# Preactivated double convolution, one image after another: two averaging products merged, a third one narrowed

## The edit

The statistics of x and the squares of x1 now lie in one tile, `stats`, with the same spacing of the columns. One product (`means`) at the end of step j = 4 averages the means of the next x and the squares of x1 of the image before, 64 columns in one; the separate product of the x1 squares at the head of j = 4 is gone. The squares of x have a tile of 32 columns, of which 16 are set by VectorE and 16 stay zero; their product reads 32 columns instead of 128. VectorE writes the squares of x1 with a stride of 3 elements into `stats`, and reads the averaged ones from another place of the bank, at j = 5 as before. One small memset is added at the start.

```diff
-        stat_x = sb("stat_x", [P, C // 2, 6])
+        stats = sb("stats", [P, 2, C // 2, 6])
+        stat_x, squared_1 = stats[:, 0], stats[:, 1]
+        both = stats.rearrange("p n c (two k) -> p k n (c two)", two=2)[:, 1]
...
-        squared = sb("squared", [P, P])
+        squared = sb("squared", [P, C])
...
+            pool.memset(squared_1, 0.0).then_inc(s_const, 1)
...
-            def x_mean(nb):
-                pe.wait_ge(s_bnx, C // 2 * (nb + 1))
-                wait(pe, s_xq, nb)
-                pe.matmul(ps_st[:, 0:C], avg[:, :], stat_x[:, :, :].rearrange("p c (two k) -> p k c two", two=2)[:, 1],
-                          start=True, stop=True).then_inc(s_xm, 1)
+            def means(b):
+                if exists(b + 1, B):
+                    pe.wait_ge(s_bnx, C // 2 * (b + 2))
+                    wait(pe, s_xq, b + 1)
+                if exists(b - 1, B):
+                    pe.wait_ge(s_ys, YS * (b - 1) + 4)
+                pe.matmul(ps_st[:, 0:2 * C], avg[:, :], both, start=True, stop=True).then_inc(s_j, 1)
 
             def x_var(nb):
                 pe.wait_ge(s_xs, XS * nb + 4)
-                pe.matmul(ps_st[:, 192:192 + P], avg[:, :], squared[:, :], start=True, stop=True).then_inc(s_xm, 1)
+                pe.matmul(ps_st[:, 4 * C:5 * C], avg[:, :], squared[:, :], start=True, stop=True).then_inc(s_xm, 1)
...
-                if exists(b - 1, B) and j == 4:
-                    if isinstance(b, int) and b == WMAX:
-                        pe.wait_ge(s_wm, 4)
-                    pe.wait_ge(s_ys, YS * (b - 1) + 4)
-                    pe.matmul(ps_st[:, 2 * C:2 * C + P], avg[:, :], squared[:, :], start=True, stop=True).then_inc(s_ym, 1)
...
-                if exists(nb, B):
-                    if j == 4:
-                        if isinstance(b, int) and b == WMAX:
-                            pe.wait_ge(s_wm, 4)
-                        x_mean(nb)
+                if j == 4:
+                    if isinstance(b, int) and b == WMAX:
+                        pe.wait_ge(s_wm, 4)
+                    means(b)
...
-                        squares(ps_st[:, C:], s_ym, s_ys, YS * pb, 2 * pb + 1, mean_1[:, :], dev, stat_1[:, 1 - e, :, :], squared)
+                        squares(ps_st[:, 2 * C:], s_ym, s_ys, YS * pb, pb + 1, mean_1[:, :], dev, stat_1[:, 1 - e, :, :],
+                                squared_1.rearrange("p c (two k) -> p k c two", two=2)[:, 1])
...
-                    dve.wait_ge(s_ym, 2 * pb + 2)
-                    dve.tensor_tensor(pick_1[:, 1, :], ps_st[:, 2 * C:3 * C], mask, ALU.mult).then_inc(s_ys, 1)
+                    dve.wait_ge(s_j, pb + 3)
+                    dve.tensor_tensor(pick_1[:, 1, :], ps_st[:, C:2 * C], mask, ALU.mult).then_inc(s_ys, 1)
```

More of the change, by code:

```diff
@@ L259, in build @@
         s_xm = sem("x_norm_product")
+        s_j = sem("x_mean_and_x1_squares_product")
         s_xq = sem("x_std")
@@ L320, in build @@
         AVG = 2 * P
-        NCONST = 5
+        NCONST = 6
         def x_oct(b, t):
@@ L575, in _ @@
                 if i == NB - 5:
-                    x_mean(0)
+                    means(-1)
                 if i == NB - 3:
@@ L643, in step @@
                         pe.wait_ge(s_xq, min(b + 1, B) if isinstance(b, int) else b + 1)
-                        pe.matmul(ps_st[:, C:2 * C], avg[:, :],
+                        pe.matmul(ps_st[:, 2 * C:3 * C], avg[:, :],
                                   stat_1[:, 1 - e, :, :].rearrange("p c (two k) -> p k c two", two=2)[:, 1],
@@ L760, in x_std @@
             def x_std(nb):
-                act.wait_ge(s_xm, 2 * nb + 2)
-                act.activation(std_x[:, :], ps_st[:, 192:192 + C], ACT.Sqrt, bias=eps[:, 0:1],
+                act.wait_ge(s_xm, nb + 1)
+                act.activation(std_x[:, :], ps_st[:, 4 * C:5 * C], ACT.Sqrt, bias=eps[:, 0:1],
                                scale=AVG / NPIX).then_inc(s_xq, 1)
@@ L958, in squares @@
                 dve.wait_ge(st, base + 3)
-                dve.tensor_tensor(total[:, :].rearrange("p (c two) -> p c two", two=2)[:, 0:C // 2], dev2[:, 1], pairs[:, 2],
+                dve.tensor_tensor(total, dev2[:, 1], pairs[:, 2],
                                   ALU.add).then_inc(st, 1)
             def x_squares(nb, e):
-                squares(ps_st, s_xm, s_xs, XS * nb, 2 * nb + 1, mean_x[:, e, :], dev, stat_x[:, :, :], squared)
+                squares(ps_st, s_j, s_xs, XS * nb, nb + 1, mean_x[:, e, :], dev, stat_x,
+                        squared.rearrange("p (c two) -> p c two", two=2))
             def x_scale(nb, e):
```

## What the kernel has to compute

```python
# 'L0_conv_weight': 9x9 Gaussian, one filter per channel
# 'L1_conv_weight_real', '_imag': (32, 32, 32, 32), input channel, output channel, mode, mode
x = x + _L0_conv_ref(_gn(x), L0_conv_weight)      # depthwise, edges padded by repetition
x = x + _L1_conv_ref(_gn(x), w_real, w_imag)      # rfft2, 32 x 32 modes mixed over channels, irfft2

def _gn(v, G=32, eps=1e-05):                      # G = number of channels
    B_, C_, H_, W_ = v.shape
    g = v.reshape(B_, G, C_ // G, H_, W_)
    m = jnp.mean(g, axis=(2, 3, 4), keepdims=True)
    s = jnp.var(g, axis=(2, 3, 4), keepdims=True)
    return ((g - m) / jnp.sqrt(s + eps)).reshape(v.shape)
```

## The kernel as it stood

| | |
|---|---|
| runs | 696.3, 698.58, 698.97 us |
| profiled execution | 697.97 us, span 696.3 us |
| granted TensorE clock over the span | 0.967 |
| TensorE matmuls (PE) busy | 623.2 us, 90%, 7539 instructions |
| TensorE weight loads (PEld) busy | 560.0 us |
| VectorE (DVE) busy | 527.4 us, 76% |
| ScalarE (ACT) busy | 444.7 us, 64% |
| GpSimd (POOL) busy | 248.8 us, 36% |
| chain that ended last, by engine | PE 61%, DMA 15%, DVE 14%, ACT 3%, issue 3% |

### Its profile

The page is one execution under the profiler, slowest core; times in us unless marked ns, Lnnn a source line. Parts: engine busy times, 40 slices in busy tenths (PEclk is TensorE's granted clock), DMA queues, the critical chain, the costliest instruction groups (busy, mean ns, idle before and its releaser), DMA issues.

```text
span 696.3 us, 21441 instructions
## 1 busy us (share of the span) xinstructions
PE 623.2 (90%) x7539; PEld 560.0 (80%) x7539; DVE 527.4 (76%) x1317; ACT 444.7 (64%) x1026; POOL 248.8 (36%) x449
## 2 busy tenths in 40 slices
PE   5999999999999999999999998479999999888850
PEld 3698988989999999999999997268888887777740
DVE  5488999997998988998998765588876765555540
ACT  3865765755877887787787574269996664444430
POOL 0000412421431541540451342765634554444440
PEclk9999999999999999999999999569999999999995
DMA  9299999856655665655655332000007999999999
GB/s 249 75 268 248 263 245 250 228 147 171 176 159 161 173 174 153 174 161 169 172 158 164 115 98 78 5 3 4 4 5 116 205 206 206 206 206 207 206 206 166
DMA packets 161094, 111.08 MB, mean 160 GB/s; under 512 B 5001, under 2 KB 144393, under 8 KB 161033
## 3 DMA queue, kind: packets, MB, share of 16 engines
q1 hardware_dynamic: 143625, 76.70, 40.1%
q0 software_dynamic: 17408, 33.56, 26.6%
HBM read 43.13 MB, written 67.11 MB: 158 GB/s over the span
## 4 chain that ended last, share of the span: by engine, by line
PE 61%; DMA 15%; DVE 14%; ACT 3%; issue 3%; SPq 1%; POOL 0%; POOLq 0%; DVEq 0%; ACTq 0%
PE bank L589 14%; PE bank L607 14%; DMA out_dram<-wall 13%; PE bank L628 13%; PE bank L719 5%; PE bank L553 5%; PE bank L674 3%; DVE arena L1086 3%; PE bank L708 2%; DVE wall L1060 2%; ACT arena L771 2%; DVE stat_x L944 2%; DVE arena L1088 2%; DVE arena L1020 1%; DVE stat L1025 1%
## 5 line engine op out<-in xcount | busy, mean ns | idle before, releaser
L794 ACT ACTIVATE arena<-bank,bias_x,rstd_x 128x128 f32<-128x128 f32 x512 | 193.3, 462 | 85.1 <-PE bank L589 82.6
L589 PE MATMUL bank<-arena 128*128 128x128 f32 x1024 | 141.9, 282 | 0.9 <-ACT arena L771 0.9
L607 PE MATMUL bank<-arena 128*128 128x128 f32 x1024 | 135.4, 275 | 0.8 <-ACT arena L794 0.8
L628 PE MATMUL bank<-t,arena 128*128 128x64 f32 x1024 | 129.7, 270 | 0.8 <-ACT arena L786 0.6
L628 PEld LDWEIGHTS bank<-t,arena 128*128 128x128 f32 x1024 | 124.5, 192 | 2.4 <-issue 1.3
L589 PEld LDWEIGHTS bank<-arena 128*128 128x128 f32 x1024 | 124.5, 192 | 1.8 <-ACT arena L771 1.0
L607 PEld LDWEIGHTS bank<-arena 128*128 128x128 f32 x1024 | 124.6, 192 | 1.0 <-ACT arena L794 1.0
L1020 DVE TENSOR_TENSOR arena<-arena,bank 128x512 f32<-128x512 f32 x128 | 87.4, 682 | 36.4 <-PE bank L607 35.0
L365 POOL TENSOR_TENSOR mstage<-mstage,dc 32x1 f32<-32x1 f32 x15 | 2.7, 182 | 303.3 <-ACT mstage L827 303.3
L719 PE MATMUL bank<-wall,t 128*64 128x256 f16 x1536 | 96.0, 275 | 15.1 <-DVE wall L1128 15.1
L514 POOL DMA_DIRECT2D out_dram<-wall x64 | 77.1, 1205 | 84.1 <-DVE wall L1134 78.2
(11 more groups left out here) (109 smaller groups left out, 704.2 us busy)
## 6 DMA issues: line engine op xcount, KB each, us to landing
arena<-in_x_dram SPq DMA_DIRECT2D x64, 512.0 KB, 4.3
out_dram<-arena SPq DMA_DIRECT2D x128, 256.0 KB, 2.5
out_dram<-wall POOLq DMA_DIRECT2D x64, 512.0 KB, 18.8
wall<-in_w_real_dram SPq DMA_DIRECT2D x16, 256.0 KB, 4.1
wall<-in_w_imag_dram SPq DMA_DIRECT2D x16, 256.0 KB, 4.4
arena<-in_tables_band_dram SPq DMA_DIRECT2D x1, 711.0 KB, 5.2
t<-in_tables_dram SPq DMA_DIRECT2D x1, 256.0 KB, 6.0
t<-in_tables_dram SPq DMA_DIRECT2D x1, 176.0 KB, 2.4
```

The lines of the kernel that those rows point to most:

```text
L589: mm = pe.matmul(ps_1[j % 2][:, q * P:(q + 1) * P], xs[:, e, c, :], tband[:, 0, c, :], start=True, stop=True)
L607: mm = pe.matmul(ps_2[k][:, q * W:(q + 1) * W], v[:, k, q, :], tband[:, 1, Q * jk + q, :], start=True, stop=True)
L628: mm = pe.matmul(ps_f1[:, q * 2 * MODES:(q + 1) * 2 * MODES], x1[:, (j - FL) % 4, q, :], fh, start=True, stop=True)
L794: ac = act.activation(v[:, j % 2, q, :], ps_1[j % 2][:, q * P:(q + 1) * P], ACT.Identity, bias=bias_x[:, e, c:c + 1], scale=rstd_x[:, e, c ...
```

## Timing with the edit

Change in run time: -0.66%.

The changed kernel takes 691.68 us (median of 9 runs) against 695.92 us for the kernel before (9 runs, the three of the table among them). The ratio is 0.9934 with a 95% interval from 0.9913 to 0.9954: 4.6 us less, give or take 1.4. One run of the changed kernel at 3312.68 us, a disturbed one, is left out of the ratio. The profiled execution took 691.46 us with a span of 689.8 us.

The account below looks back on a forecast made before the run. TensorE, busy 49.82 of 50 us, was taken to bound the image loop. Gains of 5.2 (15 images at 0.35) + 1.0 (loop end) + 0.5 (early images) = 6.7 us, less 0.7 for new waits, gave 692.6 us, range 689.5 to 696.5.

Parts of the forecast that it names:

- a product costs its place in TensorE's order: Image loop: removing the x1 squares product frees its place in TensorE's order, 0.22 us per image, over 15 images.
- the x1 squares move behind two convolution products: Image loop: the wait for the squares moves behind two conv products, row modes and mode product, more than 3 us later.
- narrowing from 128 to 32 columns would save 0.13 us per product: Variance product of x, each image: 32 columns hold 0.19 us against 0.32, saving 0.13 us, perhaps a little more.
- the end of the loop, where the wait of 1.4 us was put at 1.0 us: Half iteration finishing the last image: of TensorE's 1.4 us wait for the squares, 1.0 us counted as gain.
- 0.5 us from the early images: Early images: the other 1.8 us of waits for the squares counted at 0.5 us, VectorE being near full too.
- 0.7 us back for new waits: Whole sum: 0.7 us taken off the 6.7 us gain for new waits.
- The strongest case against it: Mixing stage: TensorE's clock falls at another point, giving back all 6 us; time stays at 698; "same" had chance 0.20.

## Looking back

### Why the time fell as predicted, and which terms of the sum were wrong

The prediction gave 692.6 us, 6.0 us less than the 698.58 us of the kernel before's first three runs. The kernel takes 691.68 us, and by the ratio 4.6 us less than before (95% interval 3.2 to 6.1), since nine runs put the kernel before at 695.92 us. That the two times lie 0.9 us apart is in part luck: the base was 2.7 us too high and the gain 1.4 us too large. The sum behind the gain came near by terms that missed on both sides.

**The main cause.** 14 small matmul products fewer, on the engine that sets the pace of the image loop, and one wait at the end of the loop that no longer holds up the mode product (the column modes of the last image, 512 columns wide). In the traces of the kernel before and the changed one, the 15 images from the first to the last product of the x1 means took 376.04 and 373.18 us, 2.86 less; the end of the loop, from there to the first product of the mixing stage, took 15.72 and 12.45 us, 3.27 less. The two were tested nearly apart. With the product of the x1 squares only moved behind the mode product, and kept, the kernel took 693.32 us, 1.7 us less than before [0.1 to 3.2]; besides the end of the loop that gained 0.7 us in the early images. With everything changed except the end of the loop, it took 693.49 us, 2.6 us less [0.9 to 4.4]. Together that is 4.3 of the measured 4.6 us.

The traces give more than the times. Their two gains add up to 6.1 us, the upper edge of the interval, and the pair of spans differs by 6.5 us: 1.3 more from the time until the first product of the x1 means, which over six traces (the two kernels and four variants) ran from 55.07 to 58.52 us in no order of the kernels, and 0.8 back in the mixing stage. By the times the end of the loop is worth about 2 us and not 3.3, and how large it is on average stays open.

**Right: a product costs its place in TensorE's order.** The prediction read 0.22 us for the x1 squares product from where the next group starts. The steady image went from 25.41 to 25.19 us. With the product only moved and kept apart it stayed at 25.42 us, so it is the count that pays. The count was one too high: 14 products are gone and not 15, as the first pass has no squares of x1 and the pass of the last image no next x. From about 210 us on, eight products gone bring 1.75 us, 0.22 us each. (The prediction also had the x1 squares move behind two convolution products; the trace has one between the two places. The more than 3 us hold: 214.48 to 218.40 us.) The merged product of 64 columns holds what the one of 32 held: from its start to the start of the second group behind it there are 1.22 us (216.95 - 215.73) in the changed kernel, and 1.22 us (219.62 - 218.40) before.

**Wrong: narrowing from 128 to 32 columns would save 0.13 us per product, 2 us in all.** It saves nothing that can be seen. With both products of squares narrowed and nothing else changed the kernel took 695.94 us, ratio 0.9998 [0.9979, 1.0017], and its steady image 25.41 us. The error is one of reading. The place was taken to the start of the next group, but that start moves with the instruction ahead of it: behind a narrow product the conv product stands 0.08 us earlier and holds 0.98 us instead of 0.90. Taken to the start of the second group behind it, both come to 1.22 us. The 0.19 us of another narrow product, with another neighbour, was no price for this one.

What the products have in common is the weight load, and that it is the price is an explanation, not a result. Each fp32 product here is two instructions with a load of 128 x 128 each, and the eight instructions of a convolution group follow each other every 0.11 us (0.89 us for 8), whether the matmul reads 128 columns or, in the row modes, 64 (0.84 us for 8). The Trainium skill says in "TensorE: Matmul & The Clock Gate", section "LDWEIGHTS (loading the stationary operand)", that a load takes the number of weight columns divided by 1.2 GHz, whatever the contraction. For 128 columns that is an estimate of 107 ns a load and 0.21 us for a product of two; the measured 0.21 us per image agree. In the trace the record of one such load lasts 192 ns, but each overlaps the next, and they start every 0.11 us. No run here varied the weights' columns, so another fixed cost of an fp32 instruction isn't ruled out. And the estimate holds for fp32 alone: the fp16 products of the mixing stage, with weights of 128 x 128 too, follow each other every 0.03 us (48 in 1.44 us).

**Wrong in size: the end of the loop, where the wait of 1.4 us was put at 1.0 us.** The pair of traces gave 3.27 us, the times about 2. Of the 3.27 us: 1.57 come because the mode product begins earlier, 1.64 because it runs at full clock, 0.06 elsewhere. The prediction discounted the first, in the belief that GpSimd and VectorE would hold the rest up; in fact VectorE's last steps of the loop had waited 3.92 us for ScalarE's square root, which stands behind the copy of the mode product, and so came earlier with it: they begin 3.76 us behind the last product of the x1 means instead of 6.65. The second it did not see. TensorE had waited 1.42 us for the squares, the granted clock was 0.52 in the 3 us behind, at the lower of its two levels (1.2 GHz) for nearly all of it, and the mode product took 3.58 us instead of 1.94. With the wait of the kernel before filled by six products that nobody reads, the mode product began as late as before and yet took 1.94 us at a clock of 1.00; the stretch came to 14.02 us. The three traces with this idle time show the lower clock in the mode product (3.58, 3.29 and 2.74 us), the three without it don't (1.94 us each). Over all runs, too, the mean granted clock of the whole span is 0.967 to 0.968 in the three kernels with the idle time and 0.970 to 0.971 in the three without. Where the clock falls, ahead of the mode product or within it, differs from trace to trace, and with it the gain: between 2.1 and 3.3 us in these traces. The Trainium skill, in "TensorE: Matmul & The Clock Gate", section "HAM oscillation — how this bites in real kernels", tells of waits for DMA of about 3 to 5 us between bursts of matmuls, after which TensorE runs at the lower clock. The traces show the same with a wait for VectorE, and a shorter one: 1.42 us were enough at this place.

**Wrong, and small: 0.5 us from the early images, 0.7 us back for new waits.** Up to 210 us the changed kernel is 1.10 us ahead in six images (153.72 us of loop before, 152.62 after), less than the 1.3 us that six removed products make. The wait of 1.7 us for the squares between 60 and 160 us is gone, and one of 1.9 us for the sum x1 has come in its place: both are waits for VectorE, which is busy for 46.7 of 50 us there (60 to 110 us) and sets the pace too. With the product only moved these images gained 0.7 us, so the place pays there and merging it adds only 0.4 us to that. The prediction named this and still counted too much: for the 15 images together, narrowing and early images included, it had 5.2 + 0.5 - 0.7 = 5.0 us, and 2.86 came.

**The strongest case against it did not come about as such.** The clock behind the loop could have given back all 6 us. The mixing stage of the changed kernel took 73.5 us against 72.6 before. The stage took 72.1 to 72.7 us in the other five traces, so that is 0.8 to 1.4 us more in a single profile. It goes nearly in order with the granted clock over the stage: 0.91 with 72.1 us, 0.90 with 72.2 twice, 0.89 with 72.7, 0.88 with 72.6 (the kernel before) and 0.87 with 73.5 (the changed one). So the rival was of the right kind, and in this pair of traces it took back 0.8 us. Whether the lower clock there belongs to the change stays open, as no run isolates it.

### What to carry to other kernels

On a full TensorE, count the small fp32 products before their columns: merging two with the same weights saved 0.21 us a time, and narrowing two per image from 128 to 32 columns nothing. To price an instruction in a pipelined stream, measure from its start to a point at least one whole group behind it, or compare the periods of the loop; the start of its neighbour shifts with it. And look at the ends of loops, where TensorE runs out of work: a wait there costs its own length and can bring a lower clock for the product behind it (2.74 to 3.58 us here instead of 1.94), so the long product that is ready goes ahead of the short one that must wait.

### What the runs showed of the hardware that was not expected

A single wait of 1.42 us, with 0.55 us of idle time shortly ahead of it, was followed by half the clock in three of three traces, while 1.58 us of products without use in its place kept it at full level. Near the start of the loop one wait of 1.81 us was followed by half the clock too (0.50 from 59.5 to 62.8 us), but waits of 1.26 to 1.29 us in four other traces were not. So not every such wait brings it. Behind the last products of the loop TensorE idles for 7.8 to 8.7 us in the six traces, and the mixing stage starts at the lower clock whatever was done ahead of it: in the changed kernel the granted clock is 0.51 from 436 to 440 us and 0.50 from 440 to 442, where the first mixing products run. The other surprise is how evenly the narrow and the wide product fit the same place: at 32, 64 and 128 columns it is 1.22 us from the product's start to the start of the second group behind it, to the hundredth.
